# Five norms moved into the blocks of the stages that follow them

**Profile.** The page is one execution under the profiler, slowest core; times in us unless marked ns, Lnnn a source line. Parts: engine busy times, 40 slices in busy tenths (PEclk is TensorE's granted clock), DMA queues, the critical chain, the costliest instruction groups (busy, mean ns, idle before and its releaser), DMA issues. The chain is left out here.

```text
span 2887.0 us, 59455 instructions
## 1 busy us (share of the span) xinstructions
PE 2571.3 (89%) x22338; PEld 1435.8 (50%) x22338; DVE 2242.3 (78%) x3236; ACT 1982.6 (69%) x4003; POOL 671.1 (23%) x621
## 2 busy tenths in 40 slices
PE   5999999994599999999679995677999999997598
PEld 2455545442344445444357774445454445443376
DVE  6888888884888888888377775467888888884687
ACT  3888888884388888888555553345688888886355
POOL 3222222210422222222042112044322222210222
PEclk6999999995599999999689997788899999997699
DMA  6333444310222222222020000002122222210100
GB/s 150 95 92 103 104 104 104 89 63 8 77 81 92 93 83 80 93 93 70 12 78 1 1 1 18 25 1 76 60 91 92 93 81 93 81 47 2 45 1 15
DMA packets 44254, 186.52 MB, mean 65 GB/s; under 512 B 8204, under 2 KB 15116, under 8 KB 43972
## 3 DMA queue, kind: packets, MB, share of 16 engines
q1 hardware_dynamic: 43400, 181.71, 20.7%
q0 software_dynamic: 512, 1.05, 0.1%
q10 hardware_dynamic: 60, 0.00, 0.0%
HBM read 116.11 MB, written 66.63 MB: 63 GB/s over the span
## 5 line engine op out<-in xcount | busy, mean ns | idle before, releaser
L613 DVE TENSOR_REDUCE L_partmax<-L_guard 128x2 f32<-128x804 f32 x1536 | 1471.3, 994 | 233.0 <-PE L_guard L754 206.6
L909 ACT ACTIVATE L_probs<-L_score 128x512 f32<-128x512 f32 (+1 forms) x2688 | 1364.0, 566 | 349.9 <-PE L_score L769 338.2
L787 PE MATMUL L_o_ps<-L_probs,L_vx 128*32 128x256 f32 (+1 forms) x9984 | 818.3, 401 | 2.9 <-issue 2.8
L769 PE MATMUL L_score<-L_qs,L_kst 32*128 32x256 f32 (+1 forms) x4992 | 749.2, 335 | 2.9 <-ACT L_probs L909 2.6
L754 PE MATMUL L_guard<-L_kst,L_qg 32*128 32x402 f32 x3072 | 702.0, 455 | 31.4 <-DVE L_partmax L613 13.3
L769 PEld LDWEIGHTS L_score<-L_qs,L_kst 32*128 32x128 f32 (+1 forms) x4992 | 465.5, 183 | 460.6 <-ACT L_probs L909 212.9
L754 PEld LDWEIGHTS L_guard<-L_kst,L_qg 32*128 32x128 f32 x3072 | 291.6, 187 | 172.3 <-issue 93.0
L787 PEld LDWEIGHTS L_o_ps<-L_probs,L_vx 128*32 128x32 f32 (+1 forms) x9984 | 200.1, 109 | 202.9 <-issue 96.3
L974 POOL CAST L_tqh<-L_tq 128x256 fp32r<-128x256 f32 x96 | 38.1, 396 | 1028.3 <-ACT L_tq L887 1027.9
L1588 ACT ACTIVATE e_gated<-e_g_ps 128x512 f32<-128x512 f32 x224 | 134.1, 599 | 198.8 <-PE e_g_ps L1500 198.0
L1655 DVE TENSOR_TENSOR e_hid<-e_gated,e_l_ps 128x512 f32<-128x512 f32 x224 | 154.0, 688 | 106.9 <-PE e_l_ps L1500 96.4
(11 more groups left out here) (311 smaller groups left out, 2839.3 us busy)
## 6 DMA issues: line engine op xcount, KB each, us to landing
L_kst<-key_stacks SPq DMA_DIRECT2D x96, 800.5 KB, 4.4
key_stacks<-L_khigh SPq DMA_DIRECT2D x46, 800.5 KB, 6.5
L_ctxT<-in_ctxT SPq DMA_DIRECT2D x26, 800.5 KB, 4.5
key_stacks<-L_klow SPq DMA_DIRECT2D x23, 800.5 KB, 7.6
e_w_stage<-in_L_experts SPq DMA_DIRECT2D x8, 768.0 KB, 4.4
key_stacks<-ones_line SPq DMA_DIRECT2D x48, 100.1 KB, 4.9
e_w_stage<-in_L_experts SPq DMA_DIRECT2D x8, 384.0 KB, 5.0
e_w_stage<-in_L_experts SPq DMA_DIRECT2D x8, 192.0 KB, 3.9
```

The lines of the kernel that those rows point to most:

```text
L613: nc.vector.tensor_reduce(partmax[:, q, 2 * half:2 * half + 2, run], bank(n)[:, :].rearrange("p (a w) -> p a w", a=2)[:, :, 0:RUN], axis=A ...
L769: done = nc.tensor.matmul(ps[0:chunk_rows(c), (c - 2 * i) * S:(c - 2 * i + 1) * S], kst[s % G][rows, keys(c)], qs[s % 2][rows, :], start=T ...
L787: last = nc.tensor.matmul(o_ps[32 * j:32 * j + 32, 0:S], vx[0:rows, g * J + j, c, :], probs[place][0:rows, c % 2, :], start=c == 0, stop=c ...
L909: nc.scalar.activation(probs[unit % PROBS][0:rows, :, :].rearrange("p c q -> p (c q)")[:, 0:wide], score_ps[n % SBANKS][0:rows, 0:wide], A ...
```

**Old kernel.**

| what | value |
|---|---|
| median of 3 runs | 2900.41 us (2899.5 to 2906.8) |
| profiled execution, its own time | 2888.82 us |
| its span | 2887.0 us |
| busy: TensorE, VectorE, ScalarE, GpSimd | 2571.3, 2242.3, 1982.6, 671.1 us |
| mean granted TensorE clock | 0.913 |
| quantised network: norm's first and last instruction, block's first | 681.97, 693.22, 694.49 |
| routing 1: norm starts, xnT complete, scores start | 1415.63, 1429.21, 1433.40 |
| local attention: norm starts, xnT complete, first load issued, first keysT | 1759.43, 1773.01, 1774.03, 1790.93 |
| routing 2: norm starts, xnT complete, scores start | 1851.19, 1864.78, 1868.83 |
| routing 3: norm starts, xnT complete, scores start | 2658.71, 2686.21, 2690.76 |

**Computes.**

```python
def _layernorm(x, axis=-1, eps=1e-05):
    m = jnp.mean(x, axis=axis, keepdims=True)
    v = jnp.var(x, axis=axis, keepdims=True)
    return (x - m) / jnp.sqrt(v + eps)
...
def _quant_weight(w):                      # layer 0, feed-forward
    s = jnp.clip(jnp.mean(jnp.abs(w)), EPS, None)
    wq = jnp.clip(jnp.round(w / s), -1.0, 1.0) * s
def _quant_act(x):
    scale = 127.0 / jnp.clip(jnp.max(jnp.abs(x), axis=-1, keepdims=True), EPS, None)
    xq = jnp.clip(jnp.round(x * scale), -128.0, 127.0) / scale
...
scores = xt @ gate_w.T                     # layers 1, 2, 3: top 2 of 8 experts
top_vals, top_idx = jax.lax.top_k(scores, TOP_K)
...
score = jnp.einsum('nqh,hk,nlk->nql', decoder_h_t, W_a, encoder_outputs)   # layer 2, attention
score = jnp.where(mask[:, None, :], -1000000000.0, score)   # keys within 16 of p_t
align = jax.nn.softmax(score, axis=2) * gauss
```

**Modification.** The helper that gave a norm its own block is gone. Each of the five norms is now part of the block of the stage that follows, so its loads are issued while the norm runs. In a routing the split of the early experts' weights moves ahead of the exponential, and the first routing splits two experts instead of one. In local attention the loads for the places come first, and VectorE computes the places ahead of the norm. In the quantised network the absolute maximum is one reduction instead of an Abs pass and a reduction, and the sum of the weights is formed ahead of the transposes.

```diff
         else:
-            norm(nc, t, m, "L1f", False)
             experts(nc, t, m, 1)
-    norm(nc, t, m, "L2a", False)
     local_attention(nc, t, m)
-    norm(nc, t, m, "L2f", False)
     experts(nc, t, m, 2)
     attention(nc, t, m, stack, 3, None, None)
-    norm(nc, t, m, "L3f", True)
     experts(nc, t, m, 3)
...
 def quantised_ffn(nc, t, m):
-        xn = outer.enter_context(nc.sbuf_tensor("q_xn", [P, TOK], F32))
-        norm(nc, t, m, "L0f", False, xn)
...
+        parts = Norm(nc, t, m, "L0f", False, xn, lambda n, *shape: sb(f"norm_{n}", *shape), lambda n: sem(f"norm_{n}"), None)
...
         @block.scalar
-            nc.scalar.activation(scratch[:, :], xn[:, :], ACT.Abs).then_inc(absolute, 1)
+            parts.scalar(act)
             act.wait_ge(w_in, 32)
...
         @block.vector
-            dve.wait_ge(absolute, 1)
-            done(nc.vector.tensor_reduce(amax[:, :], sc3, axis=AX.X, op=ALU.max))
+            parts.vector(dve)
+            done(nc.vector.tensor_reduce(amax[:, :], xn3, axis=AX.X, op=ALU.max, apply_absolute_value=True))
...
         @block.tensor
+            pe.wait_ge(stepped, 2)
+            pe.wait_ge(summed, 2)
+            nc.tensor.matmul(y_ps[0][:, 0:2], ones[:, :], wsum[:, :], start=True, stop=True).then_inc(totals, 1)
             pe.wait_ge(stepped, 9)
             for i in range(TILES):
                 last = nc.tensor.transpose(xT_ps[:, i * P:(i + 1) * P], xq[:, i * P:(i + 1) * P], identb[:, :])
             last.then_inc(turned_x, 1)
-            pe.wait_ge(summed, 2)
-            nc.tensor.matmul(y_ps[0][:, 0:2], ones[:, :], wsum[:, :], start=True, stop=True).then_inc(totals, 1)
...
 MIXTURES = {
-    1: dict(chunks=4, gated=0, linear=512, down=1024, early=1),
+    1: dict(chunks=4, gated=0, linear=512, down=1024, early=2),
...
 def route(...):
+        parts = Norm(nc, t, m, f"{tag}n", layer == 3, None, ..., [bank[:, :] for bank in t_ps])
         @block.sync
             load(sp, 0, early, w_in, w_low_ready)
+            parts.sync(sp)
             sp.wait_ge(loaded, 32)
         @block.vector
+            parts.vector(dve)
             dve.wait_ge(x_high_ready, 1)
         @block.scalar
+            parts.scalar(act)
+            parts.scalar_takes(act)
+            act.wait_ge(parts.by_scalar, 2)
+            act.wait_ge(parts.by_vector, 2)
             nc.scalar.activation(x_high[:, :], m["xnT"][:, :], ACT.Copy).then_inc(x_high_ready, 1)
+            for e in range(early):
+                split_high(e, 0, w_in, w_high_ready)
             act.wait_ge(stepped, steps_to_raise)
             if softmax_first:
                 nc.scalar.activation(other[:, :, :], score[:, :, :], ACT.Exp).then_inc(raised, 1)
             else:
                 nc.scalar.activation(c_, a, ACT.Exp).then_inc(raised, 1)
-            for e in range(early):
-                split_high(e, 0, w_in, w_high_ready)
         @block.tensor
+            parts.tensor(pe)
             pe.wait_ge(loaded, 32)
+            pe.wait_ge(parts.by_scalar, 2)
+            pe.wait_ge(parts.by_vector, 2)
...
 def local_attention(nc, t, m):
+        parts = Norm(nc, t, m, "L2a", False, None, ..., [bank[:, :] for bank in (*score_ps, *turned_ps)])
-        N_IN = 7
+        N_IN = 4
         @block.sync
-            sp.dma_start(centre[:, :], t["condB_pt"][None, :].to_broadcast([P, B])).then_inc(w_in, 16)
+            sp.dma_start(centre[:, :], t["condB_pt"][None, :].to_broadcast([P, B])).then_inc(place_in, 16)
+            sp.dma_start(row[:, :], t["key_numbers"]).then_inc(place_in, 16)
+            sp.dma_start(batch[:, :], t["numbers"][None, 0:B].to_broadcast([P, B])).then_inc(place_in, 16)
...
         @block.vector
             nc.vector.memset(floor[:, :], -MASKED).then_inc(floor_ready, 1)
-            dve.wait_ge(w_in, 16 * N_IN)
+            dve.wait_ge(place_in, 16 * 3)
...
             nc.vector.tensor_tensor(place[:, :, :], keyno[:, :, :], offset[:, :, :], ALU.add).then_inc(placed, 1)
+            parts.vector(dve)
+            dve.wait_ge(w_in, 16 * N_IN)
             done(nc.vector.tensor_tensor(gauss[:, :, :], keyno[:, :, :], by_half(centre), ALU.subtract))
...
         @block.scalar
+            parts.scalar(act)
+            parts.scalar_takes(act)
             act.wait_ge(floor_ready, 1)
...
         @block.tensor
+            parts.tensor(pe)
+            pe.wait_ge(parts.by_scalar, 2)
+            pe.wait_ge(parts.by_vector, 2)
             pe.wait_ge(w_in, 16 * N_IN)
```

More of the change, by code:

```diff
@@ L403, in tensor @@
             last.then_inc(self.turned, 1)
[L406 to L438, removed]
 def attention(nc, t, m, stack, layer, following, setup):
@@ L1036, in quantised_ffn @@
     N_W = HID * D
-    outer = ExitStack()
-    with outer:
-        xn = outer.enter_context(nc.sbuf_tensor("q_xn", [P, TOK], F32))
-        norm(nc, t, m, "L0f", False, xn)
-        ctx = outer
+    with ExitStack() as ctx:
         def sb(name, shape, dt=F32):
@@ L1053, in psum @@
             return ctx.enter_context(nc.psum_tensor(f"q_{name}", shape, dt))
+        xn = sb("xn", [P, TOK])
         w = sb("w", [P, 2, HID])
@@ L1072, in quantised_ffn @@
         y_ps = [psum(f"y_ps{i}", [P, 512]) for i in range(2)]
-        w_in, stepped, summed, totals, absolute, turned_x, xqT_ready = (
-            sem(n) for n in ("w_in", "stepped", "summed", "totals", "absolute", "turned_x", "xqT_ready"))
+        w_in, stepped, summed, totals, turned_x, xqT_ready = (
+            sem(n) for n in ("w_in", "stepped", "summed", "totals", "turned_x", "xqT_ready"))
         clip_turn = sem("clip_turn")
@@ L1108, in _ @@
             sp.wait_ge(w_in, 32)
-        @block.scalar
-        def _(act):
-            nc.scalar.activation(scratch[:, :], xn[:, :], ACT.Abs).then_inc(absolute, 1)
[L1114 to L1131, removed]
         @block.vector
@@ L1192, in _, with gelu, take_turned @@
             tiles(dve, ((0, quantise), (ADD_LAG, add)))
+        @block.scalar
+        def _(act):
+            parts.scalar(act)
+            act.wait_ge(w_in, 32)
+            for i in range(2):
+                nc.scalar.activation(h[i][:, :], w[:, i, :], ACT.Abs, accum_out=wsum[:, i:i + 1]).then_inc(summed, 1)
+            act.wait_ge(turned_x, 1)
+            nc.scalar.activation(xqT[:, :], xT_ps[:, :], ACT.Copy).then_inc(xqT_ready, 1)
+            act.wait_ge(stepped, FINAL_STEP)
+            def gelu(n, i):
+                act.wait_ge(h_ready, n + 1)
+                if later(n, 2):
+                    act.wait_ge(hstep, HSTEPS * (n - 1))
+                nc.scalar.activation(h[i % 2][:, :], h_ps[i % 2][:, :], ACT.Gelu, scale=hscale[:, bass.ds(n, 1)]).then_inc(gelu_done, 1)
+            def take_turned(n, i):
+                act.wait_ge(turned, n + 1)
+                nc.scalar.activation(hqT[i % 2][:, :], t_ps[i % 2][:, 0:HID], ACT.Copy).then_inc(hqT_ready, 1)
+            tiles(act, ((0, gelu), (TURN_LAG, take_turned)))
         @block.gpsimd
@@ L1282, in route @@
         softmax_first = layer == 2
+        parts = Norm(nc, t, m, f"{tag}n", layer == 3, None, lambda n, *shape: sb(f"norm_{n}", *shape), lambda n: sem(f"norm_{n}"),
+                     [bank[:, :] for bank in t_ps])
         ctx.callback(clear, nc, sems)
@@ L1735, in local_attention @@
         w_in, stepped, placed, gauss_ready, floor_ready = (sem(n) for n in ("w_in", "stepped", "placed", "gauss_ready", "floor_ready"))
+        place_in = sem("place_in")
         window_in = [sem(f"window_in{b}") for b in range(B)]
@@ L1741, in local_attention @@
         turned, alT_ready = sem("turned"), sem("alT_ready")
+        parts = Norm(nc, t, m, "L2a", False, None, lambda n, *shape: sb(f"norm_{n}", *shape), lambda n: sem(f"norm_{n}"),
+                     [bank[:, :] for bank in (*score_ps, *turned_ps)])
         ctx.callback(clear, nc, sems)
         block = ctx.enter_context(nc.Block())
-        N_IN = 7
+        N_IN = 4
         FIRST_STEPS = 10
@@ L1748, in _ @@
         def _(sp):
-            sp.dma_start(centre[:, :], t["condB_pt"][None, :].to_broadcast([P, B])).then_inc(w_in, 16)
+            sp.dma_start(centre[:, :], t["condB_pt"][None, :].to_broadcast([P, B])).then_inc(place_in, 16)
+            sp.dma_start(row[:, :], t["key_numbers"]).then_inc(place_in, 16)
+            sp.dma_start(batch[:, :], t["numbers"][None, 0:B].to_broadcast([P, B])).then_inc(place_in, 16)
             sp.dma_start(length_int[:, :], t["_lenS2"][None, :].to_broadcast([P, B])).then_inc(w_in, 16)
-            sp.dma_start(row[:, :], t["key_numbers"]).then_inc(w_in, 16)
             sp.dma_start(number[:, :], t["numbers"][None, 0:SPAN].to_broadcast([P, SPAN])).then_inc(w_in, 16)
-            sp.dma_start(batch[:, :], t["numbers"][None, 0:B].to_broadcast([P, B])).then_inc(w_in, 16)
             sp.dma_start(wa[:, :], t["L2_xcond_W_a"]).then_inc(w_in, 16)
```

**Estimate beforehand.** Around the five norms, chains with one engine busy at a time make what ends last a wait. Savings of 24 + 5 + 2.5 - 4, about 27 us of 2900.4, gave 2873 us, range 2864 to 2886.

**Effect.** The kernel now needs 1.2% less time.

| what | before | after |
|---|---|---|
| median of all runs of this comparison | 2901.14 us (4 runs, 2899.5 to 2906.8) | 2863.80 us (4 runs, 2861.61 to 2869.47) |
| ratio after to before | | 0.9879, 95% interval 0.9855 to 0.9902 |
| profiled execution: own time, span | 2888.82, 2887.0 us | 2862.82, 2861.0 us |
| mean granted TensorE clock of that execution | 0.913 | 0.915 |

What follows compares the result with a forecast made beforehand.

Steps and rivals of the forecast that it cites:

- The scores of the routings wait no more for their gate: Routings: gate and number loads issued ahead of the norm remove 4.2 us in the first, 4.5 us in the third.
- GpSimd's splitting off VectorE's chain: Routings: with GpSimd's weight split under the scores, VectorE's share products shorten, 3.1 us in the first, 6 us in the third.
- so 6 us goes: Third routing: four VectorE products of about 1.8 us fall to about 0.3 undisturbed, saving 6 us.
- The second routing: Routing 2: its saving was put between those of the other two routings, at 6.5 us.
- The 2 us kept back for such meetings: Taken off the sum: some of GpSimd's splitting will still meet VectorE, costing 2 us.
- The quantised network: Abs pass (1.91 us) folds in, wait for weights' sum (2.39) mostly goes, one block boundary (1.3) goes: together 5 us.
- Local attention: Loads and place arithmetic delay the norm about 5 us, yet first keysT comes 2 to 3 us sooner; 2.5 in sum.
- but the gathers run under it: Local attention: the gathers run under the norm, set against the norm being held back by about 5 us.
- Clearing and boundaries: Each norm's nine semaphores, now cleared with its stage, cost an estimated 0.4 us each, 2 us in all.
- the 4 taken off: Deduction from the summed savings: 2 us for clearing the norms' semaphores, 2 us for GpSimd's splitting still meeting VectorE.
- The rival: a lower clock of TensorE: New order keeps TensorE's clock low some 60 us more, costing about 40: near 2913 us; chance of slower 0.03.

**Why the prediction was right on the side and the mechanism, and short in size.**

Forecast were 2873 us, 27 us less than before, with a range of 2864 to 2886; measured were 2863.80 us at the median, on the lower edge of that range (0.2 us under it).

**The main cause is the overlap, not the missing blocks.** With the norms moved into the following blocks, but the loads of the routings and of local attention held until the norm's result `xnT` is complete and the weights' split, the places, the Abs pass and the sum of the weights left where they were, the kernel took 2895.7 us, against 2896.8 before (ratio 1.0008, interval 0.9985 to 1.0032). The five stretches around the norms took 284.4 us before, 281.2 so, and 252.8 with the full change. Of the 31.6 us saved there, 28.4 are work and loads that now run under something else.

**The scores of the routings wait no more for their gate: right.** Forecast were 4.2 us in the first routing and 4.5 in the third; the scores start 4.0 and 4.4 us sooner after the last write of x, and 3.3 in the second, where the semaphores of a larger stage are cleared first (VectorE's idle time ahead of that norm grew from 2.15 to 2.72 us). With the gate's loads issued only behind the norm again, and nothing else changed, the three routings took 8.3 us more.

**GpSimd's splitting off VectorE's chain: the mechanism right, two sizes too large.** VectorE's chain runs from the scores to the pairs of shares. In the first routing 3.1 us were forecast and the chain fell from 10.56 to 7.29. In the third 6 us were forecast, and it fell from 13.43 to 9.41, since GpSimd worked 8.86 us and now met two small operations of VectorE, 0.94 and 1.55 us long. The step that failed there was "so 6 us goes": the new place of GpSimd's work was not laid over VectorE's chain. In the kernel whose gate's loads wait for the norm the chain starts later, GpSimd is done before those small operations come, and the chain took 7.28 us: there the 6 us did go. The second routing was put between the others, at 6.5 us in all, without a row of its own; its wait for the gate gave 3.9 us and its chain 1.7, as GpSimd's eight products still ran from 1848.72 to 1858.91 and the chain, begun at 1853.36, fell only from 13.50 to 11.78. The 2 us kept back for such meetings covered most of these two shortfalls, 2.0 and 0.9 us. With the split behind the exponential again, as the only edit, the three chains took 10.54, 13.51 and 13.43 us, the old times to within 0.02. The Trainium skill, "SBUF — State Buffer", section "SBUF: two separate sides", says that VectorE and GpSimd arbitrate for one pair of ports as an exclusive lock, held for the whole instruction, with the loser fully blocked. The trace of that kernel agrees: VectorE's 128x128 product started 0.02 us after GpSimd's 3.42 us one and took 3.55 us.

**A gain that no term had.** The scores of the third routing took 4.83 us, for 7.00 before. They now start at once behind the transposes of the norm, in a stretch in which the granted clock was 1.00; wherever they waited for the gate's load, the clock was back at 0.50. That is 2.2 us, which the forecast did not see: luck, as far as the total goes. A second such gain is about 1 us in the first experts (298.0 to 298.4 us with one expert's weights split ahead of them, 296.9 to 297.2 with two).

**The quantised network: right.** 5 us forecast, 4.8 measured, of which 4.05 are the Abs pass and the wait for the sum of the weights (1.91 and 2.39 in the forecast; no run separates them), and 0.7 the merged block (1.3 in the forecast).

**Local attention: the side right, the size half, and one reason wrong.** The norm was held back by 4.8 us, as forecast (about 5). The first `w_keysT`, the keys transposed and masked for the first scores, came 3.5 us sooner (2 to 3 forecast), and the whole stage was 4.9 us shorter, while 2.5 was in the sum. The step that failed is the one that priced the stage by its first keysT, and with it "but the gathers run under it" as the reason: with the places computed after the norm again, and the loads still early, the first keysT came another 3.8 us sooner and the stage took 86.80 us against 86.81. What pays is the loads under the norm (90.1 us with the blocks merged and the loads late, so 3.3) and the merged block (1.6 us, from 91.75). Each is from one execution, and the same code in this stage took 85.6 to 86.8 us with the clock, so the 1.6 is little above what the clock alone does.

**Clearing and boundaries: right.** 2 us were taken off for the nine semaphores of each norm, now cleared with its stage, 0.4 us each. No row stood behind that figure; the traces bear it out. From the last write of a stage to the first instruction or load of the next, the time grew by 0.45 us after the quantised network (1.49 to 1.94), 0.57 after local attention and 0.51 to 0.52 after the routings (1.11 to 1.63 in the first), 2.6 in all. With the blocks merged and nothing overlapped, the five stretches show the net of a boundary that goes and this clearing that comes: 0.73, 0.75, 1.63, 0.08 and 0.03 us, in order of time.

**The total.** The terms of the sum made 27.5 us and the five stretches around the norms gave 31.6: local attention gave 2.4 more than forecast, the quantised network 0.2 less, and the three routings 21.9, where 24 less the 4 taken off is 20, with the 2.2 of the scores' clock in it. Between the two medians lie 37 us; the rest of that is for the most part the spread of the kernel before, of which 19 further runs had a median of 2896.8 us, 33 above the changed kernel.

**The rival: a lower clock of TensorE.** The forecast feared that the new order would keep the granted clock at half for some 60 us more and cost 40. Nothing near that came: outside the five stretches the kernel took 2602.6 us before and 2608.3 after, and between 2606 and 2619 in the four kernels with parts of the change undone. The price was too high as well. In the 19 runs 0.001 of mean clock, which over 2890 us and between levels of 0.5 and 1.0 is about 6 us more at the lower one, went with 2 us, so 60 us more would cost about 20 (an estimate from those runs). And the profile's clock row, with slices of 72 us, blurs what it was read for: in 2 us windows around the third routing the clock was 0.50, then 1.00 for about 3 us, then 0.50 again.

**What to carry to other kernels.**

When a stage gets its own block only to hold one step, ask which loads and which independent work of the next stage could be issued ahead of that step; taking the block away gains little by itself (3.2 us for five here), the overlap that it permits gains the rest (28.4 us). Before GpSimd's elementwise work is moved, lay it over VectorE's new chain: here it cost nothing under the maxima and the index searches, while a 128x128 product of VectorE that met it grew from 0.29 to 3.55 us. A change worth 1% in a kernel whose executions differ by 0.75% is read from the stretches between common events of two traces, and not from two spans.

**What the runs showed of the hardware that was not expected.**

In the third routing TensorE's granted clock rose to its upper level in the last few tenths of a microsecond of the norm's transposes, and stayed for about 3 us. Windows of 2 us in the third routing, first the kernel before, then the changed one:

```profile
2683.60:2685.60 2.00, 1.89 (x9) 1.49 (x7) 0.77 (x2) 0.60 (x1) 0.00 (x0) 0.56 0.00 0
2685.60:2687.60 2.00, 0.00 (x0) 0.00 (x0) 0.61 (x1) 0.35 (x1) 0.00 (x0) 1.00 0.00 0
2687.60:2689.60 2.00, 0.00 (x0) 0.00 (x0) 0.41 (x1) 1.98 (x2) 0.00 (x0) 0.79 0.35 16
2689.60:2691.60 2.00, 0.83 (x4) 0.84 (x5) 1.89 (x1) 0.86 (x1) 0.00 (x0) 0.50 0.74 125
```

```profile
2669.50:2671.50 2.00, 1.29 (x12) 1.33 (x12) 0.56 (x1) 1.34 (x1) 0.00 (x0) 1.00 0.00 0
2671.50:2673.50 2.00, 2.00 (x16) 2.00 (x15) 1.40 (x1) 2.00 (x4) 0.62 (x1) 0.76 0.00 0
2673.50:2675.50 2.00, 1.54 (x8) 1.44 (x7) 1.28 (x4) 1.98 (x4) 2.00 (x1) 0.50 0.00 0
```

Before, TensorE stood idle through the fast stretch (1.00, 2.4 GHz) and began the scores when the clock was at 0.50 (1.2 GHz). After, 22 of the 32 products started in it. The scores took 4.83, 5.00 and 4.84 us in the three kernels that start them at once, and 7.00, 6.99 and 7.00 in the three that wait; in routings 1 and 2, where the clock was at 0.50 throughout, they took about 7.0 us either way. The Trainium skill, "TensorE: Matmul & The Clock Gate", section "What's actually happening", says that the default state is throttled and activity releases it; the rise at the end of 3.6 us of transposes, with TensorE idle for 26.6 us ahead of them, agrees with that.

An execution's time and its mean granted clock go together: of the 19 runs of the kernel before, that at 0.915 took 2887.15 us and that at 0.904 took 2908.92, about 2 us for each 0.001. What makes the clock differ between runs of one kernel is not shown.

Not all of VectorE's work was held by GpSimd. In the first routing after, the 16 MAX8, which find the largest scores (1.19 us together), and the index searches ran beside GpSimd's products from 1430.6 to 1434.1 at the length they had before, when GpSimd was idle.
